# Twelve-head attention: queries and keys projected channel by token and spread to head rows by DMAs, in place of splits by token and TensorE transposes

## The diff under test

Queries and keys are multiplied with the channels on the partitions: three tiles of 128 channels by 256 tokens, with the weights' columns reordered so that a tile holds two bands of 32 query channels and two of 32 key channels. ScalarE writes the high halves (`HI`) and VectorE the low ones (`LO`), in one instruction each. Twelve DMAs an item spread them to the rows of `QT`, whose head slots now interleave the four terms of a channel. The maxima go to a small tile `MX`, are transposed to 12 rows, copied to `MT`, and two DMAs put them into the last row of each slot. The queries' and keys' products, the halves and their DMAs run one item ahead of the first scores; the values' products too, at the end of a step. `xT` has three buffers instead of two, and the staging and the routing ranks are one item earlier. Items of both loops are counted by one number, with common signals.

```diff
-        xT = two("xT", [P, 4, TOKENS], F16)
-        QS = two("QS", [P, HALVES, 2 * HEADS, SLOT], F16)
+        xT = [sb(f"xT{k}", [P, 4, TOKENS], F16) for k in range(3)]
+        HI = sb("HI", [P, HEADS // 4, TOKENS], F16)
+        LO = sb("LO", [P, HEADS // 4, TOKENS], F16)
+        MX = sb("MX", [P, HALVES, 2, PAIRS], F16)
+        MT = sb("MT", [HEADS, TOKENS], F16)
...
+            def place_heads(g):
+
+                if g >= 2:
+                    S, n = at(g - 2)
+                    sp.wait_ge(S["s2"].sem, S["s2"].done(n))
+
+                def place(src, first, term):
+                    for j in range(2):
+                        rows = slice(2 * HD * (2 * (first > 0) + j), 2 * HD * (2 * (first > 0) + j + 1))
+                        blocks = slice(first + PAIRS // 2 * j, first + PAIRS // 2 * (j + 1))
+                        sp.dma_start(QT[g % 2][term:P:TERMS, blocks, :], src[rows]).then_inc(heads_landed, 16)
+
+                sp.wait_ge(G["hi"].sem, G["hi"].done(g))
+                for first, term in ((0, 0), (0, 1), (PAIRS, 0), (PAIRS, 2)):
+                    place(HI, first, term)
+                sp.wait_ge(G["lo"].sem, G["lo"].done(g))
+                for first, term in ((0, 2), (PAIRS, 1)):
+                    place(LO, first, term)
+
+            def place_maxima(g):
+
+                sp.wait_ge(G["mTs"].sem, G["mTs"].done(g))
+                for b in range(2):
+                    row = SLOT * (b + 1) - 1
+                    sp.dma_start(QT[g % 2][row:row + 1, 0:PAIRS, :], MT[PAIRS * b:PAIRS * (b + 1), :]).then_inc(maxima_landed, 16)
...
+            for g in range(2):
+                transpose_x(g)
+            place_heads(0)
+            for j in range(ITEMS):
+                if j + 2 < SEQS:
+                    transpose_x(j + 2)
+                for g in groups_at(1, j):
+                    rows_to_dram(g)
+                if j == 3:
+                    rows_to_all(0)
+                if j + 1 < ITEMS:
+                    place_heads(j + 1)
+                if j == 5:
+                    rows_to_all(1)
+                if 2 <= j - 5 < SEQS:
+                    rows_to_all(j - 5)
+                if SEQS <= j + 2 < ITEMS:
+                    transpose_x(j + 2)
+                if j >= SEQS + 4:
+                    store(j - SEQS - 4, j % 2)
+                place_maxima(j)
...
+            def front_high(g):
+
+                act.wait_ge(G["qk"].sem, G["qk"].done(g))
+                if g:
+                    act.wait_ge(heads_landed, 16 * PAIRS * 2 * g)
+                nc.scalar.activation(HI[:].rearrange("p a b -> p (a b)"), bank(1, 2)[:, 0:HEADS // 4 * TOKENS], ACT.Copy, scale=1 / WS).then_inc(G["hi"].sem, 1)
...
+            def front_low(g):
+
+                dve.wait_ge(G["hi"].sem, G["hi"].done(g))
+                nc.vector.scalar_tensor_tensor(LO[:].rearrange("p a b -> p (a b)"), bank(1, 2)[:, 0:HEADS // 4 * TOKENS], 1 / WS,
+                                               HI[:].rearrange("p a b -> p (a b)"), ALU.mult, ALU.subtract).then_inc(G["lo"].sem, 1)
...
+            def rows_of_maxima(g):
+
+                dve.wait_ge(G["mT"].sem, G["mT"].done(g))
+                if g:
+                    dve.wait_ge(maxima_landed, 32 * g)
+                nc.vector.tensor_copy(MT[:], bank(0).bitcast(F16)[0:HEADS, 0:TOKENS]).then_inc(G["mTs"].sem, 1)
...
+            def front_heads(g):
+
+                W, col, passes = weights_of(g)
+                pe.wait_ge(x_landed[g % 2].sem, x_landed[g % 2].done(g - g % 2, 32))
+                for p in range(HEADS // 4):
+                    for i_, (kx, kw, K) in enumerate(passes):
+                        i = mm(bank(1, 2)[:, p * TOKENS:(p + 1) * TOKENS], W[0:K, kw, col + p * P:col + (p + 1) * P], xT[g % 3][0:K, kx, :],
+                               start=(i_ == 0), stop=(i_ == len(passes) - 1))
+                i.then_inc(G["qk"].sem, 1)
...
-            def front_rT(S, n, s):
+            def front_maxima(S, n, s):
 
                 pe.wait_ge(S["max"].sem, S["max"].done(n))
-                slots_T(bank(1, 2).bitcast(F16), s, range(HEADS // 2)).then_inc(S["rT"].sem, 1)
+                for h in range(HALVES):
+                    i = nc.tensor.transpose(bank(0).bitcast(F16)[0:HEADS, h * P:(h + 1) * P], MX[:, h].rearrange("p a b -> p (a b)"), ident16[:])
+                i.then_inc(G["mT"].sem, 1)
...
                     if k == 0:
-                        pe.wait_ge(S["rTs"].sem, S["rTs"].done(n))
+                        pe.wait_ge(maxima_landed, 32 * (number(S, n) + 1))
```

More of the change, by code:

```diff
@@ L38 @@
 GROUPS = HEADS // 4
+PAIRS = HEADS // 2
 SLOT = 64
+TERMS = 4
+ITEMS = 2 * SEQS
 EXPERTS = 4
@@ L281, in build @@
         stored = [sig(f"stored{s}", 8) for s in range(2)]
-        b_x_landed = [sig(f"b_x_landed{s}", 16) for s in range(2)]
-        c_x_landed = [sig(f"c_x_landed{s}", 16) for s in range(2)]
+        x_landed = [sig(f"x_landed{s}", 16) for s in range(2)]
+        G = {name: sig(f"g_{name}") for name in ("qk", "v", "hi", "lo", "vs", "mT", "mTs")}
+        heads_landed, maxima_landed = sem("heads_landed"), sem("maxima_landed")
         t_sig = sem("t_sig")
@@ L317, in items, with at, number @@
             return [(i - k, (i - k) % 2) if 0 <= i - k < SEQS else None for k in range(stages)]
+        def at(g):
+            return (B_, g) if g < SEQS else (C_, g - SEQS)
+        def number(S, n):
+            return n if S is B_ else SEQS + n
         def wait_prior(eng, S, name, n):
@@ L440, in _, with transpose_x @@
             sp.dma_start(w1_raw, d["w1"][:, 0:2]).then_inc(ld_w1, 16)
-            def transpose_x(S, landed, n, s, used, count=None):
+            def transpose_x(g):
+                S, n = at(g)
                 sp.wait_ge(S["xc"].sem, S["xc"].done(n))
-                sp.wait_ge(used.sem, count)
-                for h in range(HALVES):
-                    sp.dma_start_transpose(xT[s][:, :, h * P:(h + 1) * P], XS[s][:, h, :]).then_inc(landed[s].sem, 16)
+                if g >= 3:
+                    B, m = at(g - 3)
+                    if B is B_:
+                        sp.wait_ge(G["v"].sem, G["v"].done(g - 3))
+                    else:
+                        sp.wait_ge(C_["hm"].sem, C_["hm"].done(m))
+                for h in range(HALVES):
+                    sp.dma_start_transpose(xT[g % 3][:, :, h * P:(h + 1) * P], XS[g % 2][:, h, :]).then_inc(x_landed[g % 2].sem, 16)
+            def place_heads(g):
[18 more added lines that the diff above has]
+                    sp.dma_start(QT[g % 2][row:row + 1, 0:PAIRS, :], MT[PAIRS * b:PAIRS * (b + 1), :]).then_inc(maxima_landed, 16)
             def rows_to_dram(g):
@@ L568, in tok_step @@
                     row_power(rstd[s], shift[s], rv[s], S["ve"], S["x"], S["rs"], n)
-            tok_end = pipeline(pool, tok_step, 5, late={SEQS: lambda: stage(0, 0), SEQS + 2: lambda: stage(1, 1)})
+            tok_end = pipeline(pool, tok_step, 5, late={SEQS: lambda: stage(0, 0), SEQS + 1: lambda: stage(1, 1)})
             zero = pool.to_reg(0.0)
@@ L590, in residual, with causal_step @@
                 nc.gpsimd.tensor_tensor(tiles(BASE, n), h2[s][:], x3[s][:], ALU.add).then_inc(B_["base"].sem, 1)
-            def causal_step(soon, mid, back, last, entry=None):
+            def causal_step(later, mid, back, last, entry=None):
                 S = B_
+                if later:
+                    stage(*later)
                 if last:
@@ L617, in causal_step, with ffn_step @@
                     stage_masked(pool, nc.gpsimd, *entry)
-            def ffn_step(soon, mid, last, tail=None, rows=None):
+            def ffn_step(later, mid, last, tail=None, rows=None):
                 S = C_
@@ L652, in ties @@
                                             pattern=[[-1, TOKENS]], channel_multiplier=1).then_inc(tiles_set, 1)
-            for i in range(SEQS + 2):
-                soon, _, mid, back, last = items(i, 5)
-                if i == 1:
+            for j in range(SEQS + 1):
+                later, _, _, mid, back, last = items(j + 2, 6)
+                if j == 0:
                     tok_end()
-                if i == 2:
+                if j == 1:
                     ties()
[L660 to L663, removed]
+                causal_step(later, mid, back, last, entry=(j + 2 - SEQS, j % 2) if j + 2 >= SEQS else None)
+            for j in range(1, SEQS + 3):
+                later, _, _, mid, _, last = items(j + 2, 6)
+                ffn_step(later, mid, last, tail=(SEQS - 1, 1) if j == 1 else None, rows=(SEQS - 3 + j, (j + 1) % 2) if j < 3 else None)
         @block.scalar
@@ L743, in _ @@
-                                                       SEQS + 1: lambda: first_layer_high((1, 2))})
+                                                       SEQS + 2: lambda: front_high(0)})
             act.wait_ge(tiles_set, 9)
[L746 to L754, removed]
@@ L813, in rows_T, with causal_step @@
```

(133 more changed lines are left out.)

224 lines of the change are left out of this document (61 added, 163 removed).

## The program it belongs to

```python
# causal layer, on the normalised h
q, k, v = jnp.split(x @ W_qkv.T, 3, axis=-1)       # 12 heads of 16
att = jnp.einsum('bhqd,bhkd->bhqk', q, k) * scale
att = jnp.where(causal[None, None, :, :], att, -jnp.inf)
out = jnp.einsum('bhqk,bhkd->bhqd', softmax(att), v) ... @ W_proj.T
# feed-forward layer, on normalised, scaled, shifted and masked rows
h = jnp.einsum('becd,fd->becf', xg, w1) + b1       # 768 hidden + 3 * 192
x_mlp, x_qkv = (h[..., :MLP_HID], h[..., MLP_HID:])
attn = jax.nn.softmax(jnp.einsum('bhqd,bhkd->bhqk', q, k) * scale, axis=-1)
x_attn = jnp.einsum('bhqk,bhkd->bhqd', attn, v)
x_mlp = jax.nn.gelu(x_mlp, approximate=False)
```

## Baseline

| | before |
|---|---|
| time, median of 3 runs | 503.13 us (501.63 to 503.82) |
| profiled execution | 501.11 us, its span 499.2 us |
| TensorE matmul, busy | 415.5 us (83%) |
| TensorE weight load, busy | 307.8 us (62%) |
| VectorE, busy | 338.1 us (68%) |
| ScalarE, busy | 262.7 us (53%) |
| GpSimd, busy | 230.0 us (46%) |
| granted TensorE clock, mean | 0.947 of full |

### One profiled run, no edit

The page is one execution under the profiler, slowest core; times in us unless marked ns, Lnnn a source line. Parts: engine busy times, 40 slices in busy tenths (PEclk is TensorE's granted clock), DMA queues, the critical chain, the costliest instruction groups (busy, mean ns, idle before and its releaser), DMA issues.

```text
span 499.2 us, 10799 instructions
## 1 busy us (share of the span) xinstructions
PE 415.5 (83%) x4122; PEld 307.8 (62%) x4122; DVE 338.1 (68%) x774; ACT 262.7 (53%) x410; POOL 230.0 (46%) x391
## 2 busy tenths in 40 slices
PE   0999898885457889999999976878999999999794
PEld 0877687774444466566567554646767676776564
DVE  4016587688856768888888868668777877774500
ACT  1122555455324464674565452768494956749470
POOL 3733144446541624754764837082625436182323
PEclk9999998798667999999999979899999999999999
DMA  4963000001010001301111012020211112010001
GB/s 144 397 233 111 3 0 1 0 1 21 0 22 1 9 15 24 64 2 22 23 44 24 2 22 64 3 64 3 63 44 40 44 38 68 14 38 18 16 2 33
DMA packets 24950, 21.69 MB, mean 43 GB/s; under 512 B 18499, under 2 KB 22725, under 8 KB 24261
## 3 DMA queue, kind: packets, MB, share of 16 engines
q1 hardware_dynamic: 24132, 19.45, 13.2%
q0 software_dynamic: 768, 1.57, 0.9%
HBM read 15.21 MB, written 1.61 MB: 34 GB/s over the span
## 4 chain that ended last, share of the span: by engine, by line
PE 37%; ACT 9%; issue 8%; DVE 8%; POOL 7%; DMA 2%; SPq 1%; POOLq 0%; DVEq 0%; ACTq 0%
PE PS L1296 30%; ACT PT L774 4%; PE PS L1455 3%; PE PS L1530 2%; PE PS L1326 2%; DMA xT<-XS 2%; ACT QT L765 1%; ACT QS L753 1%; DVE QS L1079 1%; DVE QT L1105 1%; POOL PT L601 1%; DVE bsr L989 1%; POOL X L350 1%; SPq L447 1%; DVE ON L1128 1%
## 5 line engine op out<-in xcount | busy, mean ns | idle before, releaser
L1114 DVE TENSOR_REDUCE QS<-PS 128x4 f16<-128x1024 f32 (+2 forms) x88 | 100.6, 1179 | 28.5 <-PE PS L1296 27.2
L774 ACT ACTIVATE PT<-PS 128x1024 f32<-128x1024 f32 (+1 forms) x88 | 84.1, 990 | 26.6 <-PE PS L1296 26.6
L1296 PE MATMUL PS<-QT 64*128 64x256 f16 (+1 forms) x768 | 64.2, 266 | 9.5 <-ACT PT L774 3.7
L1296 PEld LDWEIGHTS PS<-QT 64*128 64x128 f16 x768 | 24.8, 95 | 47.3 <-issue 24.2
L1296 PE MATMUL PS<-PT,VA 128*32 128x256 f32 (+1 forms) x768 | 49.4, 360 | 3.0 <-POOL PT L601 2.8
L1455 PE MATMUL PS<-ident,QS 128*128 128x128 f16 x576 | 38.6, 223 | 12.2 <-DVE QS L1079 8.6
L524 POOL TENSOR_TENSOR rstd<-rv,half_neg 128x2 f32<-128x2 f32 x24 | 18.1, 755 | 59.9 <-DVE rv L997 59.1
L1455 PEld LDWEIGHTS PS<-ident,QS 128*128 128x128 f16 x576 | 34.3, 100 | 16.2 <-ACT QS L753 7.1
L601 POOL TENSOR_SCALAR_AFFINE_SELECT PT<-PT 128x1536 f32<-128x1536 f32 x16 | 25.4, 1588 | 35.0 <-ACT PT L774 34.9
L791 ACT COPY OT<-PS 96x512 f32<-96x512 f32 x16 | 9.3, 582 | 59.9 <-PE PS L1326 59.9
L671 ACT COPY PT<-PS 97x512 f32<-97x512 f32 x24 | 14.1, 586 | 47.5 <-PE PS L1326 37.5
(11 more groups left out here) (159 smaller groups left out, 918.8 us busy)
## 6 DMA issues: line engine op xcount, KB each, us to landing
w1c_raw<-route_rows SPq DMA_DIRECT2D x8, 512.0 KB, 3.6
fold<-in_fold_l SPq DMA_DIRECT2D x2, 1158.0 KB, 5.7
H<-in_w SPq DMA_DIRECT2D x1, 1536.0 KB, 15.3
out<-h SPq DMA_DIRECT2D x8, 192.0 KB, 2.1
fold<-in_w SPq DMA_DIRECT2D x1, 1344.0 KB, 5.8
fold<-in_fold_r SPq DMA_DIRECT2D x1, 1152.0 KB
w1c_raw<-in_w SPq DMA_DIRECT2D x1, 672.0 KB, 14.9
PT<-in_wqkv SPq DMA_DIRECT2D x1, 576.0 KB, 12.9
```

The lines of the kernel that those rows point to most:

```text
L774: nc.scalar.activation(dst, pair_view(6 - 2 * (k % 2), nh // 2, w), ACT.Exp, scale=SCALE).then_inc(S["exp"].sem, 1)
L1114: nc.vector.tensor_reduce(dst, pair_view(2 * (k % 2), nh // 2, w), AX.X, ALU.max, negate=True).then_inc(S["max"].sem, 1)
L1296: return nc.tensor.matmul(out, l, r, start=start, stop=stop, skip_group_check=free)
```

## Expected

The prediction took TensorE to bound both attention loops, with ScalarE and VectorE pacing parts of each step. Gains of 22 and 16 us, less 2 us for the maxima, gave 503 - 36 = 467 us, range 450 to 488.

## Timing with the edit

The edit cost 9.4% of the run time.

The changed kernel takes 548.94 us (median of 5 runs, 548.49 to 552.23) against 503.13 us (5 runs too). The ratio is 1.094, with a 95% interval of 1.091 to 1.096: slower by 46 us, where 467 us was forecast.

The account below looks back on a forecast made before the run.

Parts of the forecast that it names:

- 22 us in the second loop: Second loop: nearly all of the removed TensorE time is gained, 8 x 2.8 = 22 us.
- 16 in the causal loop: First loop: exponentials and reductions keep their pace, products no longer fill the gaps; 2 us counted, 16 us in all.
- the way of the maxima: Maxima to the second scores: a DMA landing of about 2.5 us, mostly hidden under other work; 2 us taken off.
- TensorE's own work still sets the step.: Both attention loops: no other engine is freed less than TensorE, whose removed work was 2.9 to 3.2 us an item.
- 0.8 us of gain lost a step: First loop: 2 us of gain counted, against 2.8 in the second, as exponentials and reductions keep their pace.
- its worst case: SyncE, in order: 14 more DMAs at 1.25 us, 17.5 us in a 16 us step; about 515 us; slower had 0.10.

## Looking back

### Why the prediction was wrong

The prediction said 467 us, with a 10% chance of slower; the kernel took 548.9. It took the matmuls that the change removes as time gained, 22 us in the second loop and 16 in the causal loop less 2 for the way of the maxima. The main cause of the outcome is that the removed work had been filling waits, and that new work and new hand-overs now stand in series on engines that work strictly in order: unread transposes put back into the waits gave back 8.5 us in five causal steps, and one staging moved ahead of its place in GpSimd's order gave back 15.5 us.

The traces of the two kernels (499.2 and 550.5 us long) are compared here by stretches between points that both have. From the end of the embedding layer to item 0's finished attention rows (the entry) the changed kernel is 18.3 us slower; over the five causal steps behind it, items 0 to 5, 13.7 (102.4 us instead of 88.7); over the passage into the second loop, items 5 to 9, 14.4; over six steps of the second loop it is equal. Another 5.1 us come before the end of the embedding layer and are not explained. The granted clock is given as a share of full; its two levels are 1.00 and 0.50.

- **"TensorE's own work still sets the step."** This is the step that failed. TensorE was busy 93% of the five causal steps (82.8 of 88.7 us), but the removed transposes and the products stood in the time that ScalarE needs for five chunks of exponentials. Taken out, they left waits of 1.3, 0.5, 0.5 and 1.3 us in a step. The prediction counted this as 0.8 us of gain lost a step. What it left out is the clock: behind such waits the products with the values ran at 0.50 in four of the five steps and took 1.93 us instead of 1.07, the granted clock over the five steps fell from 1.00 to 0.85, and TensorE's busy time stayed at 81.4 us though about 200 matmuls were gone. With item 2 staged earlier and 24 useless transposes a step put back, the clock was 1.00 and the five steps took 93.8 us, where the earlier staging alone left them at 102.3: 8.5 of the 13.7 us. The transposes alone gave 94.4 us at 0.98.
- **The entry, +18.3 us.** The prediction put it at nothing: "one item ahead" was read as a pipeline that only hides. It also means that before item 0 can go on, item 2 must be staged, turned and multiplied. GpSimd had item 2 behind the last norm of the embedding layer, which itself waited behind VectorE's maxima of item 0; TensorE waited 10.8 us for item 2's rows and 6.1 for item 0's maxima. Moving that staging ahead of the norm, alone, took the entry from 50.0 to 34.5 us, against 31.7 before, and the kernel to 532.0 us.
- **The DMAs.** The sum put the issuing of 14 more DMAs an item at nothing, and its worst case at 1.25 us each; the twelve that spread the heads took 0.59 each, 7.5 us an item. In the steps that cost nothing: with two of the twelve the five causal steps took 103.1 us against 102.4. But SyncE is in order too, and at the entry the maxima, ready at 162.9 us, stood behind a transposing DMA whose rows were not staged and then behind the twelve; with two of the twelve the entry took 45.2 us instead of 50.0. The Trainium skill, "DMA: Bandwidth & Descriptors", section "Issuing engines are not separate DMA queues", calls the time that a sequencer needs to start a DMA usually small beside the DMA. Here it is 0.59 us beside 2.0 us to landing for one, and a chain of twelve ahead of something urgent is not small. The 2 us taken off for the way of the maxima were too little by the entry alone: TensorE waited 6.1 us for them there, 1.2 us once in the six steps of the second loop and never in the five causal steps.
- **The second loop gained nothing, where 22 us were forecast.** From item 9 on six steps took 128.7 us against 128.8. TensorE's busy time fell there by 6.5 us (120.1 to 113.6), where the forecast gain was 17 for six steps. Its waits for exponentials rose from 4.7 to 12.5 us, and its clock fell from 0.99 to 0.95. Even at full clock little was gained: three of these steps, at 1.00, took 21.3 us where the kernel before needs 21.9, 0.6 us of the forecast 2.8, because 1.8 us less of matmuls left 1.1 us more of waits. One reason is seen in the order of a step: the next item's 15 products (1.8 us) and ScalarE's high halves (0.8 us) now come before the first exponential, where only the 10 products of the queries (1.0 us) did before. That it is the cause is not shown: a kernel with both moved behind the first scores, VectorE's part behind the ranks and item 2 staged early took 132.3 us for these steps. Its waits for exponentials were still 11.6 us, it waited 3.9 us for a copy of ScalarE's (0.8 after), and its clock was 0.94. No run filled the waits of the second loop.

Behind the first point: the Trainium skill, "TensorE: Matmul & The Clock Gate", section "A second HAM failure mode: psum-queue depth-cycling", tells of a kernel in which short idle times between groups of matmuls made the array swing between half and full clock. The traces of the causal loop agree: 1.00 with the steps filled, 0.85 with waits between the second scores, 0.98 and 1.00 when filled again. But such waits do not always bring the lower clock: a step of the second loop (428.8 to 450.2 us) has 1.3, 0.5 and 0.5 us of them at 1.00.

What stays open: most of the 14.4 us of the passage from item 5 to item 9. There the changed kernel's trace shows TensorE waiting 7.7 us for the routing probabilities, which VectorE makes behind its low halves and for which it did not wait before, 5.3 us instead of 1.1 for exponentials, and a clock of 0.78 instead of 0.94; the wait for staged rows, 5.4 us, is no longer than before (5.8). In the kernel with the new work behind the first scores and the ranks, the wait for the routing was gone, but 10.1 us of waits for the DMAs of the maxima came in its place, and the passage took 102.4 us, against 104.7 with the early staging alone and 92.4 before.

The 5 us by which early staging and filling together leave the five causal steps above before (93.8 against 88.7) are better known. The two of these steps in which TensorE waits for the routing took 19.4 us and the other three 18.3, so these waits hold about 2 us. The rest is argued to be the order of the new work: with it behind the first scores and the ranks, the one causal step that ran at full clock took 17.2 us, with nothing filled. The first three such steps, at 0.83 and 0.84, took as long as without the reordering.

### What to carry to other kernels

Before counting removed TensorE work as gain, look at what would stand in its place in the same step: if the lines around it are released by another engine, the removed work turns into waits, and the rest can also cost more at a lower clock; what the clock costs can be measured by putting unread matmuls there. When work is moved one item ahead, write down for the pipeline's first items, engine by engine, what each in-order queue now waits for before it reaches the old critical item; a single staging in the wrong slot cost 15.5 us here. An urgent small DMA does not belong behind a wait for a later item's data in the same queue.

### What the runs showed of the hardware

- The granted clock fell to a mean of 0.83 over a causal step (239.9 to 260.0 us after, with TensorE busy for 16.6 of 20.2 us) although no single wait for another engine in it was longer than 1.3 us. With 24 identity transposes in each step, 1.7 us of work in 18.8 us, it was 1.00 over the five steps.
- Waits of this length did not always come with a lower clock: 1.3, 0.5 and 0.5 us in a step of the second loop at 1.00 (428.8 to 450.2 us, TensorE busy for 19.1 of 21.4), and in the reordered kernel two causal steps with the same matmuls and the same waits of 1.3 and 1.4 us ran at 0.83 (19.7 us) and 1.00 (17.2 us).
- A DMA that spreads 32 rows over every fourth partition, 48 KB, takes 0.59 us to issue and 2.0 us to land; the two that put the maxima into one row each take 0.71 us to issue. The transposing ones take 1.25 and 2.5 us as before.
